# Which PSUM banks the dense matmul units of a fused FFN-attention-FFN kernel rotate through

## The chip, the cores and the metric

The kernel runs on one core of a Trainium2 chip. The metric is the device time of one execution in microseconds (us); the median of the runs is compared.

## The reference

A transformer block with two half-weighted feed-forward layers around the attention, over 2 x 1024 tokens of width 512. The comments are added here.

```python
x = x + 0.5 * ffn(layernorm(x), w1, s1, w2, s2, w3, s3)   # x: (2, 1024, 512), float32
x = x + attention(layernorm(x), wq, wk, wv, wo)           # 32 heads of 16, rotary, causal
x = x + 0.5 * ffn(layernorm(x), w1, s1, w2, s2, w3, s3)   # the same weights

def ffn(x, ...):                    # W1, W3: (1376, 512), W2: (512, 1376), unpacked from 4-bit pairs
    h = silu(x @ W1.T) * (x @ W3.T)
    return h @ W2.T
def attention(x, ...):
    q, k = rotary(x @ wq.T), rotary(x @ wk.T)
    p = softmax(where(causal, q @ k.T * 16 ** -0.5, -1e30))
    return (p @ (x @ wv.T)) @ wo.T
```

The weights of the feed-forward layers come as two signed 4-bit values to a byte, with one scale for 64 values.

## The kernel before

Every product is taken to nearly float32 by splitting both factors into a high part of type float32r and the rest (xh and xl for the activations, gs for the gated values, pairs within a weight slot), and adding high*high, high*low and low*high. So a dense product is a chain of twelve 128x512 matmuls (four for the depth of 512, times three) into one PSUM bank.

**Units.** The 2048 tokens are handled in four chunks of 512. `PASSES` gives sixteen passes: f1 (first feed-forward) and q (queries, keys, values) for the four chunks, then, behind the attention, o (output projection) and f2 (second feed-forward). `stream()` writes one list of units, `ITEMS`, in the order in which all engines work through it. Those on TensorE (PE) are `PE_UNITS`; N[u] is a unit's number in it, from 0 to 432:
- a and b: the two products of one tile of 128 hidden rows (11 tiles to a pass); y: one of three groups of hidden rows times W2, for one of four token tiles; qk, v, o: projections. These are chains of twelve (y of the last group nine).
- turn: four 128x128 transposes of a normalized token tile; prep and prepq: four transposes of weights, in passes 0 and 1 only. TensorE transposes by a matmul with the identity, into a bank too.

**Who empties a bank.** PE adds one to f_ok at the end of a unit; VectorE (DVE) adds one to f_free when it has read the bank for the last time, in the same order of units. For an a unit ScalarE (ACT) first reads the bank (th, tanh, line 1303), then DVE (ub, 1132); for a b unit DVE (gb, 1141), then ACT splits off the high part (gs, 1328) and GpSimd (POOL) the low part (980), which lets y read it (gl_ok). For turn, prep and prepq, ACT copies the high part and DVE subtracts it for the low part (xl 1122, slot 1127). For y DVE adds into the residual (1151). For qk DVE multiplies by cosine and sine (1165 to 1173), POOL adds (985, 986) and makes the low parts (991), and ACT stores them. Each engine works strictly in its own order. In pass 0, DVE, ACT and POOL also unpack the weights (DVE 1084 and 1086, ACT 1273, POOL 975, deq_ok), ahead of the prep units that read them.

**Banks.** `fb` has RING = 7 banks of 128x512; the eighth, `po`, belongs to the attention. The attention's tiles take all seven in turn. Dense units take unit number modulo BANKS = 3, so PE waits, ahead of unit n, for f_free to reach n - 2, which means that unit n - 3 was read out. Shortly before the attention, from unit 237 on, score tiles (`AHEAD`, in the "pre" steps of SCHEDULE) run among the dense units, in banks 3 to 6. The dense units of the first half end with number 264. Behind the attention PE waits until all tiles are read (`FIRST_AFTER`, the first o unit, number 265).

**The end.** The last four y units are written by `last_sums`: the products of hidden tiles 8 and 9 run for three token tiles before the wait for tile 10's low part, those of the fourth behind it.

**Loads.** Weight tiles stand in four SBUF slots. SyncE (SP) reloads a slot when PE has ended the last unit that used it; all its transfers go through one queue of issues, in order.

## Time and profile before

| | us |
|---|---|
| median of three runs (1437.31 to 1445.57) | 1438.16 |
| the profiled execution | 1438.66 |
| its span, first to last instruction | 1436.9 |

The profile is a page on that one execution; a line number is a line of the kernel. PE's mean granted clock is 0.993 of full speed. The dense work ahead of the attention takes the first 588 us or so, the attention runs until about 1018, and the rest is dense again. Of the page's other shares of the span: DVE is busy for 56%, ACT for 36%, POOL for 29%. Matmuls overlap: the profile gives one of 128x512 a duration of 0.39 us, while the next one starts 0.227 us after it. So PE's busy time hides short stalls, and a stall is best read from start to start.

### The profile page before, as it was taken

How to read it: one execution, taken by the hardware profiler on the slowest of the kernel's cores; microseconds unless marked ns; L12 is line 12 of the kernel's file. 1: busy time of each engine (PE TensorE's matmuls, PEld its weight loads, DVE VectorE, ACT ScalarE, POOL GpSimd, SP SyncE). 2: the span in 40 equal slices, each digit the busy share in tenths (PEclk: the TensorE clock that was granted, in tenths of full speed). 3: DMA queues.
4: the chain of work that ended last, by engine and by line, in shares of the span. 5: the costliest groups of instructions: out<-in, count | busy, mean ns of one | idle time of the engine just before them, and what ended most of it. 6: DMA issues, size and time to landing. Idle time of an engine off the chain costs nothing.

```text
span 1436.9 us, 23251 instructions
## 1 busy us (share of the span) xinstructions
PE 1393.1 (97%) x9220; PEld 994.1 (69%) x9220; DVE 806.3 (56%) x1424; ACT 513.5 (36%) x749; POOL 415.3 (29%) x490
## 2 busy tenths in 40 slices
PE   5899999999999999999999999999999999999999
PEld 4677878778888877555455455454687888888887
DVE  5764444552533286589898898895442232443222
ACT  3452221111211110477777767777311121111110
POOL 3441112763111271723322322341221131121111
PEclk9999999999999999799999999999999999999999
DMA  7336986777575685834334346322056667645653
GB/s 267 147 147 263 337 319 244 288 275 238 192 255 212 206 293 181 243 93 112 93 74 112 91 104 145 87 66 91 12 213 229 234 241 245 247 180 189 247 197 126
DMA packets 78155, 270.66 MB, mean 188 GB/s; under 512 B 14624, under 2 KB 26592, under 8 KB 56544
## 3 DMA queue, kind: packets, MB, share of 16 engines
q1 hardware_dynamic: 58272, 225.90, 45.7%
q0 software_dynamic: 9984, 25.44, 6.9%
q10 hardware_dynamic: 9792, 17.83, 3.7%
q8 instruction: 75, 1.23, 0.4%
q14 instruction: 32, 0.26, 0.1%
HBM read 204.11 MB, written 64.49 MB: 187 GB/s over the span
## 4 chain that ended last, share of the span: by engine, by line
PE 86%; DVE 5%; ACT 2%; POOL 2%; issue 2%; ACTq 1%; DMA 1%; POOLq 0%; DVEq 0%
PE fb L1433 41%; PE fb L1503 16%; PE po L1635 10%; PE fb L1591 7%; PE fb L1617 6%; PE fb L1556 3%; DVE max_half L1213 2%; PE fb L1478 1%; ACTq L1348 1%; POOL gs L991 1%; DMA slot<-slots_scratch 1%; PE fb L1576 1%; ACT probs L1373 1%; DVE xn L1116 0%; DVE slot L1127 0%
## 5 line engine op out<-in xcount | busy, mean ns | idle before, releaser
L1433 PE MATMUL fb<-xh,slot 128*128 128x512 f32 (+1 forms) x1664 | 530.6, 393 | 10.2 <-DVE xl L1122 3.2
L1433 PEld LDWEIGHTS fb<-xh,slot 128*128 128x128 f32 (+1 forms) x1664 | 309.7, 186 | 83.7 <-DVE ub L1132 4.6
L1433 PE MATMUL fb<-xl,slot 128*128 128x512 f32 (+1 forms) x832 | 324.6, 390 | 0.0
L1373 ACT ACTIVATE probs<-fb 128x1024 f32<-128x1024 f32 (+1 forms) x276 | 253.0, 940 | 103.0 <-PE fb L1556 62.6
L1213 DVE TENSOR_REDUCE max_half<-fb 128x1 f32<-128x512 f32 (+2 forms) x448 | 261.0, 642 | 34.0 <-PE fb L1591 25.0
L980 POOL TENSOR_TENSOR gs<-gb,gs 128x512 fp32r<-128x512 f32 (+1 forms) x88 | 113.5, 1290 | 531.2 <-ACT gs L1328 531.1
L1503 PE MATMUL fb<-slot,gs 128*128 128x512 f32 (+1 forms) x1020 | 243.8, 394 | 3.4 <-DVE slot L1127 3.4
L1503 PEld LDWEIGHTS fb<-slot,gs 128*128 128x128 f32 (+1 forms) x1020 | 188.5, 188 | 49.0 <-issue 4.4
L1303 ACT ACTIVATE th<-fb 128x512 f32<-128x512 f32 (+1 forms) x88 | 52.5, 596 | 422.6 <-PE fb L1433 417.7
L1433 PEld LDWEIGHTS fb<-xl,slot 128*128 128x128 f32 (+1 forms) x832 | 155.1, 186 | 33.0
L1132 DVE SCALAR_TENSOR_TENSOR ub<-th,fb 128x512 f32<-128x512 f32 (+1 forms) x88 | 60.5, 687 | 205.4 <-ACT th L1303 205.4
L1635 PE MATMUL po<-probs,vq 128*17 128x512 f32 (+3 forms) x1536 | 158.8, 501 | 4.2 <-ACT probs L1373 4.0
L1151 DVE SCALAR_TENSOR_TENSOR y<-fb,y 128x512 f32<-128x512 f32 x96 | 66.1, 690 | 127.5 <-PE fb L1503 121.7
L1617 PE MATMUL fb<-qs,ks 50*128 50x512 f32 (+3 forms) x528 | 120.5, 400 | 3.6 <-DVE gb L1173 1.4
L1141 DVE TENSOR_TENSOR gb<-ub,fb 128x512 f32<-128x512 f32 (+1 forms) x88 | 60.4, 687 | 102.7 <-PE fb L1433 102.3
L1556 PE MATMUL fb<-edge,pick 64*128 64x64 bf16 (+1 forms) x1792 | 111.9, 200 | 0.0
L1213 DVE TENSOR_REDUCE rowmax<-fb 128x2 f32<-128x256 f32 (+2 forms) x192 | 103.4, 594 | 12.2 <-PE fb L1556 9.5
L1591 PE MATMUL fb<-ks,qs 48*128 48x512 f32 (+3 forms) x528 | 107.7, 414 | 1.1 <-ACT probs L1373 0.4
L1591 PEld LDWEIGHTS fb<-ks,qs 48*128 48x128 f32 x528 | 52.3, 189 | 74.2 <-issue 67.7
L1617 PEld LDWEIGHTS fb<-qs,ks 50*128 50x128 f32 x528 | 63.1, 192 | 27.1 <-DVE max_half L1213 10.2
L1433 PE MATMUL fb<-slot,xh 128*128 128x512 f32 x256 | 80.2, 394 | 1.3 <-DVE xl L1122 1.1
L1556 PEld LDWEIGHTS fb<-edge,pick 64*128 64x128 bf16 x1792 | 57.2, 96 | 34.3 <-issue 18.8
(92 smaller groups left out, 1256.8 us busy)
## 6 DMA issues: line engine op xcount, KB each, us to landing
slot<-slots_scratch SPq DMA_DIRECT2D x141, 1024.0 KB, 5.7
slots_scratch<-slot SPq DMA_DIRECT2D x17, 1024.0 KB, 3.9
slots_scratch<-stage SPq DMA_DIRECT2D x8, 1024.0 KB, 10.4
o_scratch<-osb POOLq DMA_DIRECT2D x32, 256.0 KB, 3.4
ks<-kh_scratch SPq DMA_DIRECT2D x44, 128.0 KB, 6.1
qs<-qh_scratch POOLq DMA_DIRECT2D x88, 64.0 KB, 2.5
v_scratch<-va SPq DMA_DIRECT2D x16, 272.0 KB, 2.1
vq<-v_scratch POOLq DMA_DIRECT2D x16, 272.0 KB, 7.4
```

Source lines behind the costliest of these rows:

```text
L980: nc.gpsimd.tensor_tensor(g[0:n, 1, :], gb[k % 2][0:n, :], g[0:n, 0, :].bitcast(F32), ALU.subtract).then_inc(gl_ok, 1)
L1132: nc.vector.scalar_tensor_tensor(out=ub[k % 2][0:r, :], in0=th[k % 2][0:r, :], scalar=1.0, in1=bank(u)[0:r, :], op0=ALU.add, op1=ALU.mult) ...
L1141: nc.vector.tensor_tensor(gb[k % 2][0:r, :], ub[k % 2][0:r, :], bank(u)[0:r, :], ALU.mult).then_inc(f_free, 1)
L1151: nc.vector.scalar_tensor_tensor(out=y[c % 2][:, t, :], in0=bank(u)[:, :], scalar=0.25, in1=y[c % 2][:, t, :], op0=ALU.mult, op1=ALU.add). ...
L1213: nc.vector.tensor_reduce(to, scores, AX.X, ALU.max).then_inc(mx_ok, 1)
L1373: nc.scalar.activation(pr[g % 2][:, 2 * pair:2 * pair + 2, 0:width], banks[:, a:a + 2, 0:width], ACT.Exp, scale=SCALE).then_inc(ex_ok, 1)
L1433: last = nc.tensor.matmul(bank, w, x, start=i == 0, stop=i == len(pairs) - 1)
L1503: last = nc.tensor.matmul(bank(u)[:, :], h, v, start=ht == hts[0] and part == 0, stop=ht == hts[-1] and part == 2)
L1556: return nc.tensor.matmul(cols, pick[i][part][at, :], edge[i][at, :].unsqueeze(1).broadcast_to([ROWS, cols.shape[1], ROWS]), start=False, ...
L1591: last[x] = nc.tensor.matmul(outs[x][:, n, :], qs[q % RINGQ][at, i // HQ, p, i % HQ * P:(i % HQ + 1) * P], ks[q % RINGQ][at, p, half * HAL ...
L1617: last = nc.tensor.matmul(step_bank(g, pair, x)[:, to:to + width], ks[q % RINGQ][at, pair, j * P:(j + 1) * P], qs[q % RINGQ][at, half, pai ...
L1635: last = nc.tensor.matmul(po[32 * h:32 * h + ONES, HALF - width:HALF], vq[q % 2][:, j, h, :], pr[g % 2][:, h, at:at + width], start=j == 0 ...
```

## The change

Dense units get their bank from a table. Up to unit 232, and again from unit 265 on, they rotate through all seven banks. From unit 233 (`BESIDE`, four units ahead of the one beside which the first score tiles run) to 264 they stay in banks 0 to 2. The wait ahead of a unit is for the unit that held its bank last (`DENSE_BEFORE`), so for unit n - 7 in place of n - 3 where seven are used. The first tile in each of banks 3 to 6 waits for the last dense unit there (`DENSE_LAST`). `last_sums` runs all four token tiles ahead of its wait. No matmul, eviction or transfer is added or removed; the engines other than PE have the same instructions and waits in the same order.

```diff
--- before.py
+++ after.py
@@ -458,6 +458,30 @@
                 AT["event", u] = pos
     for i in items:
         AT[ITEMS[i]] = pos
+
+
+
+
+FIRST_AFTER = N["o", PASS["o", 0], 0]
+BESIDE = min(N[ITEMS[i]] for kind, _, items in SCHEDULE if kind == "pre" for i in items if ITEMS[i] in N) - RING + BANKS
+
+
+def dense_banks():
+    of, old, last = [], [], {}
+    at = 0
+    for n in range(len(PE_UNITS)):
+        if n in (BESIDE, FIRST_AFTER):
+            at = 0
+        count = BANKS if BESIDE <= n < FIRST_AFTER else RING
+        of.append(at % count)
+        at += 1
+        old.append(last.get(of[n]))
+        last[of[n]] = n
+    return of, old
+
+
+DENSE_BANK, DENSE_BEFORE = dense_banks()
+DENSE_LAST = {i: max(n for n in range(FIRST_AFTER) if DENSE_BANK[n] == i) for i in range(RING)}
 
 
 QUERIES = {}
@@ -596,7 +620,6 @@
                 pr = [sb(f"probs{i}", [P, 4, HALF], F32, heads) for i in range(2)]
                 osb = [sb(f"osb{i}", [P, HALF], F32, heads) for i in range(2)]
         banks = ctx.enter_context(nc.psum_tensor("fb", [P, RING, CHUNK], F32))
-        fb = [banks[:, i, :] for i in range(BANKS)]
         po = ctx.enter_context(nc.psum_tensor("po", [P, HALF], F32))
 
         f_ok, f_free = sem("f_ok"), sem("f_free")
@@ -632,12 +655,11 @@
         o_out = [sem(f"o_out{i}") for i in range(2)]
         sums_in, inverted, inv_out = sem("sums_in"), sem("inverted"), sem("inv_out")
 
-        FIRST_AFTER = N["o", PASS["o", 0], 0]
         RING_X = LAST_X[PASS["q", 2]]
         LAST_PREP = max(N[u] for u in PE_UNITS if u[0] in ("prep", "prepq"))
 
         def bank(u):
-            return fb[N[u] % BANKS]
+            return banks[:, DENSE_BANK[N[u]], :]
 
         def score_bank(u, x=0):
             return banks[:, BANK_OF["unit", u][x], :]
@@ -1441,8 +1463,8 @@
                     if what in ("a", "b", "qk", "v") and u[1] not in ready:
                         ready.add(u[1])
                         pe.wait_ge(f_free, N["turn", u[1], CT - 1] + 1)
-                    if n >= BANKS:
-                        pe.wait_ge(f_free, n - BANKS + 1)
+                    if DENSE_BEFORE[n] is not None:
+                        pe.wait_ge(f_free, DENSE_BEFORE[n] + 1)
                     if n == FIRST_AFTER:
                         pe.wait_ge(ex_ok, 2 * STEPS)
                         pe.wait_ge(mx_ok, len(UNITS))
@@ -1539,15 +1561,14 @@
 
                     if t == 0:
                         pe.wait_ge(gl_ok, NUMBER["b", m, hts[-2]] + 1)
-                        for to in range(BANKS):
-                            pe.wait_ge(f_free, N["y", m, group, to] - BANKS + 1)
+                        for to in range(CT):
+                            pe.wait_ge(f_free, DENSE_BEFORE[N["y", m, group, to]] + 1)
                             for i, (w, x) in enumerate(products(to, hts[:-1])):
                                 nc.tensor.matmul(bank(("y", m, group, to))[:, :], w, x, start=i == 0, stop=False)
                         pe.wait_ge(gl_ok, NUMBER["b", m, hts[-1]] + 1)
-                    whole = t >= BANKS
-                    pairs = products(t, hts if whole else hts[-1:])
+                    pairs = products(t, hts[-1:])
                     for i, (w, x) in enumerate(pairs):
-                        last = nc.tensor.matmul(bank(u)[:, :], w, x, start=whole and i == 0, stop=i == len(pairs) - 1)
+                        last = nc.tensor.matmul(bank(u)[:, :], w, x, start=False, stop=i == len(pairs) - 1)
                     last.then_inc(f_ok, 1)
 
                 def add_mask(tiles, i, x, part, end):
@@ -1565,6 +1586,8 @@
                             pe.wait_ge(mx_ok, old + part + 1)
                         else:
                             pe.wait_ge(ex_ok, 2 * old + pair[0] + 1)
+                    elif BANK_OF[key][x] >= BANKS:
+                        pe.wait_ge(f_free, DENSE_LAST[BANK_OF[key][x]] + 1)
 
                 def turn_max(u):
                     _, q, half = UNITS[u]
```

In the printed orders, x12 after a row means twelve in a row, and the waits name semaphores, not their values. PE's first units of the program are prep (from deq) and turn (from xn). Before:

```order
L1478 MATMUL fb<-ident,xn0 128x128 [waits norm_ok]
L1478 MATMUL fb<-ident,xn0 128x128 x3
L1456 MATMUL fb<-ident,deq10 128x128 [waits deq_ok]
L1456 MATMUL fb<-ident,deq10 128x128 x3
L1478 MATMUL fb<-ident,xn1 128x128 [waits norm_ok,f_free]
L1478 MATMUL fb<-ident,xn1 128x128 x3
L1478 MATMUL fb<-ident,xn0 128x128 [waits norm_ok,f_free]
L1478 MATMUL fb<-ident,xn0 128x128 x3
L1478 MATMUL fb<-ident,xn1 128x128 [waits norm_ok,f_free]
```

The same place of PE in the changed kernel (its lines are numbered 22 higher):

```order
L1500 MATMUL fb<-ident,xn0 128x128 [waits norm_ok]
L1500 MATMUL fb<-ident,xn0 128x128 x3
L1478 MATMUL fb<-ident,deq10 128x128 [waits deq_ok]
L1478 MATMUL fb<-ident,deq10 128x128 x3
L1500 MATMUL fb<-ident,xn1 128x128 [waits norm_ok]
L1500 MATMUL fb<-ident,xn1 128x128 x3
L1500 MATMUL fb<-ident,xn0 128x128 [waits norm_ok]
L1500 MATMUL fb<-ident,xn0 128x128 x3
L1500 MATMUL fb<-ident,xn1 128x128 [waits norm_ok]
```

Nothing moved; the three turns no longer wait for a bank. Elsewhere in the dense stretches the f_free wait stays and only its value falls.

The end of the program on PE, `last_sums`: gs2 and gs3 hold hidden tiles 8 and 9, gs4 tile 10. Before:

```order
L1545 MATMUL fb<-slot0,gs2 128x512 [waits f_free]
L1545 MATMUL fb<-slot0,gs2 128x512 x2
L1545 MATMUL fb<-slot0,gs3 128x512 x3
L1550 MATMUL fb<-slot2,gs4 128x512 [waits gl_ok]
L1550 MATMUL fb<-slot2,gs4 128x512 x2
L1550 MATMUL fb<-slot2,gs4 128x512 [waits f_free]
L1550 MATMUL fb<-slot2,gs4 128x512 x2
L1550 MATMUL fb<-slot2,gs4 128x512 [waits f_free]
L1550 MATMUL fb<-slot2,gs4 128x512 x2
L1550 MATMUL fb<-slot0,gs2 128x512 [waits f_free]
L1550 MATMUL fb<-slot0,gs2 128x512 x2
L1550 MATMUL fb<-slot0,gs3 128x512 x3
```

And in the changed kernel:

```order
L1567 MATMUL fb<-slot0,gs2 128x512 [waits f_free]
L1567 MATMUL fb<-slot0,gs2 128x512 x2
L1567 MATMUL fb<-slot0,gs3 128x512 x3
L1571 MATMUL fb<-slot2,gs4 128x512 [waits gl_ok]
L1571 MATMUL fb<-slot2,gs4 128x512 x2
L1571 MATMUL fb<-slot2,gs4 128x512 [waits f_free]
L1571 MATMUL fb<-slot2,gs4 128x512 x2
L1571 MATMUL fb<-slot2,gs4 128x512 [waits f_free]
L1571 MATMUL fb<-slot2,gs4 128x512 x2
L1571 MATMUL fb<-slot2,gs4 128x512 [waits f_free]
L1571 MATMUL fb<-slot2,gs4 128x512 x2
```

Six matmuls of the fourth token tile moved ahead of the wait for gl_ok.

## Rows read from the trace of the kernel before

**Rows 1.** The page's busy times: us, share of the span, instructions.

```profile
PE 1393.1 (97%) x9220; PEld 994.1 (69%) x9220; DVE 806.3 (56%) x1424; ACT 513.5 (36%) x749; POOL 415.3 (29%) x490
```

**Rows 2.** Waits of PE, 0 to 500 us: total us, times, longest.

```profile
PE fb L1433 <- DVE ub L1132: 3.0, 6, 0.5
```

**Rows 3.** The same from 1018 us to the end.

```profile
PE fb L1433 <- DMA slot<-slots_scratch: 0.8, 1, 0.8
```

**Rows 4.** Timeline of PE: start us, us, what, count, [idle before <-releaser].

```profile
82.08 0.60 PE L1456 MATMUL fb<-ident,deq 128*128 128x128 f32 x4
82.75 0.39 PE L1433 MATMUL fb<-xl,slot 128*128 128x512 f32 x1
...
160.45 1.03 PE L1471 MATMUL fb<-ident,packed 128*128 128x128 f32 x8
162.01 0.50 PE L1433 MATMUL fb<-xh,slot 128*128 128x512 f32 x1 [0.53 <-DVE ub L1132]
162.35 0.39 PE L1433 MATMUL fb<-xl,slot 128*128 128x512 f32 x1
...
453.83 0.50 PE L1433 MATMUL fb<-xh,slot 128*128 128x512 f32 x1 [0.54 <-DVE ub L1132]
```

**Rows 5.** Chain that ended last, 0 to 200 us: start us, us, what.

```profile
20.81 4.47 PE fb L1433 x12
...
89.04 2.74 PE fb L1433 x12
...
157.62 3.00 PE fb L1433 x12
...
176.97 2.93 PE fb L1503 x12
```

**Rows 6.** Timeline of PE at its first turns.

```profile
15.09 1.06 PE L1478 MATMUL fb<-ident,xn 128*128 128x128 f32 x4
17.38 1.97 PE L1478 MATMUL fb<-ident,xn 128*128 128x128 f32 x8 [1.24 <-DVE xl L1122]
```

**Rows 7.** Timeline of PE and POOL in pass 0, 76 to 91 us.

```profile
76.04 1.03 PE L1478 MATMUL fb<-ident,xn 128*128 128x128 f32 x8
...
77.66 0.66 PE L1456 MATMUL fb<-ident,deq 128*128 128x128 f32 x4 [0.58 <-DVE y L1151]
...
79.54 0.39 PE L1433 MATMUL fb<-xl,slot 128*128 128x512 f32 x1
...
89.47 1.04 POOL L975 TENSOR_TENSOR deq<-deq,scales 128x512 f32<-128x512 f32 x1 [1.10 <-ACT deq L1273]
```

**Rows 8.** Timeline of PE at the value units of pass 2.

```profile
272.41 0.39 PE L1433 MATMUL fb<-slot,xl 128*128 128x512 f32 x1
273.94 0.73 PE L1433 MATMUL fb<-slot,xh 128*128 128x512 f32 x2 [1.14 <-DVE xl L1122]
```

**Rows 9.** Chain that ended last, 296 to 330 us.

```profile
297.48 1.29 POOL th L985
...
319.37 1.78 ACTq L1348
...
326.05 4.15 PE fb L1433 x17
```

**Rows 10.** Chain behind the attention.

```profile
1085.25 9.38 DMA slot<-slots_scratch
...
1425.17 4.36 PE fb L1545 x18
```

**Rows 11.** Stretch by engine: us, busy and count of PE, PEld, DVE, ACT, POOL; PEclk, DMA.

```profile
594.00:607.60 13.60, 13.60 (x96) 7.31 (x96) 7.91 (x16) 6.85 (x9) 12.85 (x20) 0.50 0.75 154
```

**Rows 12.** Chain in the attention's first steps.

```profile
604.23 1.84 PE po L1635 x8
...
608.08 0.98 PE po L1635 x8
...
610.65 0.98 PE po L1635 x8
```

## The prediction

> **What bounds the kernel now.** I read the busy times of the page first. PE is busy for 97% of the span and no other engine for more than 56% [rows 1], so only PE's stalls can be won; the matmuls themselves stay as they are. Next I read PE's waits, once for the dense part ahead of the attention and once for that behind it. Ahead of it, many short waits end with a DVE eviction; the plainest kind is a first-product chain that waits for the ub of the unit three before it, six times [rows 2]. Behind it no wait for an eviction is long enough for the list; the longest wait there is for a weight slot [rows 3]. So nearly all there is to win lies in the first 500 us. A wait for f_free can be of two sorts, though, and the view doesn't tell them apart: for a free bank, which the change ends, or for the data that this same eviction wrote (a weight slot, xl), which it doesn't. I told them apart by unit number, and read each stall from start to start in PE's timeline. Last I read the chain of waits, to see where PE is behind DVE, ACT or POOL anyway.
>
> **How a stall is measured.** Without one, the second matmul of a chain stands 0.67 us behind the start of four transposes (82.08 to 82.75), and four further transposes take 0.43 us more (1.03 less 0.60) [rows 4]. So behind the eight at 160.45 it would stand at 161.55. It stands at 162.35: 0.80 us, ended by the ub of the unit three before [rows 4].
>
> **The change part by part.**
>
> (a) That pattern (a unit, two transposing units, then the unit that needs the first one's bank) comes five times: in pass 0 at 26.67, in pass 1 at 162.01, 194.23 and 202.52, in pass 5 at 453.83 (the second and the last stand in [rows 4]). 5 x 0.80 = 4.0 us.
>
> (b) In pass 1, four y units start just behind the eviction that frees their bank; such a chain takes 2.93 us from the end of the transposes, against 2.74 where nothing waits; I take 0.17 for each. Two a units take 3.00, which is 0.22 more than such a chain needs with the fill behind transposes. One y unit at 385 loses 0.17 too [rows 5]. 4 x 0.17 + 2 x 0.22 + 0.17 = 1.3 us.
>
> (c) The first turns. The third turn waits from 15.95 (0.86 behind the start of the one at 15.09, four transposes at half clock) to 17.38 for the bank [rows 6]. Without that, the last two turns end 1.4 us earlier, but their ACT and DVE evictions queue behind those of the earlier ones, and the first chain could start at 19.83 in place of 20.81. The chain that starts there takes 4.47 us, against 2.74 later, since about eight of its twelve matmuls run at half clock [rows 5]. I expect the clock to rise at the same moment, so that ten of them do: two times 0.2 us is lost. 0.98 - 0.41 = 0.57 us; ends 0 and 1.4.
>
> (d) Pass 0, 66 to 92 us. Behind the eight transposes at 76.04 the next unit and the chain behind it would have their second matmul at 76.04 + 0.67 + 2 x 0.43 = 77.57, and have it at 79.54 [rows 7]; two y units ahead lose 0.17 and 0.27. That is 2.4 us of bank waits. PE would then come upon the unpacking: the prep unit that now starts at 91.62 needs POOL's product that starts at 89.47 and lands at 90.51 [rows 7]. If that doesn't move, 1.1 us is kept; if all moves, 2.4. In that stretch DVE and ACT wait twice for PE (DVE 0.86 us ahead of a gb), so some of it moves: following their order I get 0.9 us for this product. Kept: 2.0 us.
>
> From 40 to 60 us PE has bank waits as well (43.68, 51.80), yet right behind each it needs a low part that DVE writes 1.4 us after the freeing one. There the unpacking on DVE and ACT sets the pace, and I count nothing.
>
> (e) The value units of pass 2. The last matmul of the chain before starts at 272.41, and the next one could follow 0.23 behind it, at 272.64; it starts at 273.94 [rows 8]. That is 1.3 us, with the slower second matmul (0.1) and a short wait at 269.79 (0.1) together 1.5. The low part that freed this bank is needed as data only at 279.5, and from 297.48 on POOL starts from a PE result, so the gain goes on: 1.5 us.
>
> (f) From 297.48 to 326.05 the chain runs over POOL, ACT's stores and DVE [rows 9]. PE has four stalls there (304.24, 305.80, 313.41, 317.25, together about 3.2 us). The last ends with a low part of xl, that is data, whose time hangs on that chain and not on PE. So the banks give nothing up to 317.25. Only the chain at 326.05, which waits for the bank of the first a unit behind ACT's stores, gives 0.6 us.
>
> (g) Behind the attention: 0.17 and 0.33 at the turns of pass 10, 0.16 at those of pass 14, 0.17 at 1312.44: 0.8 us. A further 0.2 at 1082.70 is lost again: the slot for 1094.67 is issued at 1085.25 behind sixteen small loads on SP's queue and takes 9.38 us [rows 10].
>
> (h) The end. PE runs 18 + 18 matmuls without a stall, the first half in 4.36 us [rows 10]. Now it is 24 + 12, with the same last matmul: nothing won. The first three outputs come 1.4 us later than now and meet the fourth's: 0.1 us lost.
>
> (i) The added waits of the first score tiles are for units that were read out 10 us before. The evictions keep their order. PE may run seven units ahead and never needs that many.
>
> Sum: 4.0 + 1.3 + 0.6 + 2.0 + 1.5 + 0.6 + 0.8 - 0.1 = 10.7 us. The profiled execution took 1438.66 us (span 1436.9 and 1.8 around it); it becomes 1427.9. The median of the runs shown is 0.5 lower, so I say 1427.4. With the ends of (c) and (d), and (e) and (f) at nothing or full, the sum lies between 7.1 and 12.0: 1426.1 to 1431.1.
>
> **The clock.** After 590.5 us the granted clock is 0.50 for 17 us, although PE is busy for all of the stretch from 594 to 607.6 [rows 11]; that followed PE gaps of 1.4, 0.3 and 0.4 us around the first score steps. A score step takes 3.85 us there (604.23 to 608.08) and 2.57 behind it (608.08 to 610.65) [rows 12]. The dense stretches with all the stalls above have full clock from 24 us on. So I count no clock gain in them, and let the low stretch stand, since the gaps ahead of it are none of the banks'.
> The Trainium skill, page "TensorE: Matmul & The Clock Gate", section "A second HAM failure mode: psum-queue depth-cycling", says that short PE idles between groups that cycle through PSUM banks can make the clock swing between its two levels. By that rule the dense stalls would cost clock too, and the change would win more than their sum; the trace disagrees for these stalls, with full clock granted through all of them.
>
> **The rivals.**
> 1. The stalls come back as data waits. For it: (d) and (f) show that DVE, ACT and POOL are close behind PE in passes 0 and 3. Against it: from pass 1 on the slots land 4 us or more ahead of use and DVE is mostly waiting for PE. If (c) to (f) give nothing and half of (a) is lost: 10.7 - 4.7 - 2.0 = 4.0 us, 1434.2. A low-clock stretch one third longer ends there too.
> 2. The low-clock stretch goes away. The program reaches it 10 us earlier, and the gaps may fall otherwise. It is worth at most half of 17 us; by the step times, 1 - 2.57/3.85 = a third of it, 5.7 us less what ACT's stores hold back, say 5: 1422.4.
> 3. Slower. The mechanism: a matmul start to start of 0.227 us grows when PE's output goes to seven banks in turn. Some 3550 dense matmuls would now do so. It cancels the gain at 10.7/3550 = 3.0 ns each and makes the kernel 1% slower at 7.1 ns. Against it: among the score tiles PE already changes between banks 0 to 2 and 3 to 6, with the same 0.227. At 8 ns: 1427.4 + 28 = 1455.
> 4. The change doesn't do what it says, for instance since f_free counts in order and a late eviction holds all later ones. Then DVE's order sets PE's pace and the time stays at 1438. Against it: at 162.01 DVE has long nothing else to do.
>
> **How the numbers follow.** My forecast 0.62, rival 1 0.21, rival 2 0.11, rival 3 0.03, rival 4 0.03. The predicted time is 1427.4. The range goes from just below rival 2 to just above rival 1, 1421.5 to 1435.0, and leaves out rivals 3 and 4 and some tails: 1 to 2 in 10. A change of 1%, 14.4 us, is about what a measurement of this kernel can tell from none. Faster by over 1% means below 1423.8: rival 2 and little of the forecast, 0.13. Slower: 0.03. Within 1%: 0.84.
>
> **What would show it.** Right: no PE stall at the five places of (a) (the chain 0.67 or 1.10 us behind the start of the transposes), all ub waits of [rows 2] gone but perhaps those for data, the chain at 45.16 earlier by 1.4 us only, the prep unit of 91.62 at about 88.3, the first a unit of pass 4 (now 317.25) at 308.9 (0.6 + 4 x 0.8 + 2.0 + 1.1 + 1.5 earlier), the start of the attention 10 us earlier, its length the same. Wrong: (a) if a wait for gl_ok or a slot stands where the bank wait was; (d) if PE waits longer for POOL's product; (e) if the chain at 297.48 moves by less than the value units; the whole if the attention is longer or shorter by over 1 us, which would be the clock, or if 96 matmuls in a row take more than 21.8 us.

## The result and the profile after

The changed kernel takes 1435.4 us by the median of 20 executions (1427.7 to 1440.7), the kernel before, run in turn with it, 1443.8: a ratio of 0.9943, interval 0.9926 to 0.9961. It is 0.57% faster, within 1%, as forecast; but the time lies 8.0 us above the predicted 1427.4 and 0.4 above the range. The profiled execution took 1437.28 us, with a mean granted clock of 0.982 against 0.993 before. Three executions of the kernel before, of those run beside the experiments, took 1768 to 2164 us at a clock of 0.56 to 0.71 and are in none of the figures.

The page, PE's share of it against [rows 1]:

```profile
PE 1397.4 (97%) x9220; PEld 999.4 (70%) x9220; DVE 806.9 (56%) x1424; ACT 513.8 (36%) x749; POOL 415.5 (29%) x490
...
PEclk9999999999999999899999999988999999999999
```

PE is busy for 4.3 us more than before with the same 9220 matmuls, so some of them ran at a lower clock. PE's waits (us in total, times, longest), first some of those from 0 to 500 us, then the one from 1018 us to the end, against [rows 2, 3]:

```profile
PE fb L1525 <- DVE slot L1149: 3.7, 2, 1.9
PE fb L1500 <- DVE xn L1138: 2.8, 2, 2.4
PE fb L1455 <- DVE xl L1144: 2.4, 1, 2.4
PE fb L1455 <- issue: 2.3, 1, 2.3
...
PE fb L1455 <- DMA slot<-slots_scratch: 1.1, 1, 1.1
```

No wait for a ub is left. What is left ends with data: a slot that DVE wrote, xn, xl. PE's timeline at places that the prediction named, against [rows 4, 8]:

```profile
101.11 1.64 PE L1525 MATMUL fb<-slot,gs 128*128 128x512 f32 x6
104.63 2.53 PE L1525 MATMUL fb<-slot,gs 128*128 128x512 f32 x6 [1.89 <-DVE slot L1149]
...
158.34 1.03 PE L1493 MATMUL fb<-ident,packed 128*128 128x128 f32 x8
159.13 0.48 PE L1455 MATMUL fb<-xh,slot 128*128 128x512 f32 x1
159.44 0.40 PE L1455 MATMUL fb<-xl,slot 128*128 128x512 f32 x1
...
267.05 0.62 PE L1455 MATMUL fb<-slot,xh 128*128 128x512 f32 x2
...
310.30 0.76 PE L1455 MATMUL fb<-xh,slot 128*128 128x512 f32 x1 [2.33 <-issue]
...
445.87 1.03 PE L1500 MATMUL fb<-ident,xn 128*128 128x128 f32 x8
446.66 0.48 PE L1455 MATMUL fb<-xh,slot 128*128 128x512 f32 x1
```

The second matmul stands 1.10 us behind the start of the eight transposes (158.34 to 159.44), where it stood 1.90 behind [rows 4]. At 104.63 and 310.30 PE waits for data in one long piece. And the clock, in a table by stretch (columns as in [rows 11]):

```profile
101.00:105.10 4.10, 2.21 (x12) 1.56 (x11) 2.39 (x3) 2.45 (x3) 1.28 (x1) 1.00 0.55 226
105.10:108.50 3.40, 3.40 (x12) 2.72 (x11) 0.69 (x1) 0.45 (x1) 0.00 (x0) 0.50 0.75 308
...
309.90:313.30 3.40, 3.00 (x7) 2.46 (x8) 1.49 (x3) 0.00 (x0) 2.44 (x3) 0.50 0.87 314
930.00:958.50 28.50, 27.17 (x315) 13.86 (x314) 25.72 (x46) 21.55 (x28) 14.47 (x13) 1.00 0.32 82
958.50:979.00 20.50, 20.50 (x165) 10.35 (x167) 11.88 (x24) 9.15 (x11) 1.57 (x3) 0.50 0.18 56
```

At about the end of each of those two waits the clock goes to half, 1.2 GHz, for 3.4 us. (Such a change to half clock is called a fall below.) The trace of before has none between 24 and 590 us; another execution of the same kernel, `ctl_before`, has one at 46.0, behind idle times of 1.27 and 0.83 us. A third fall here, at 43.7 behind a data wait of 1.65 us, costs nothing in the end: the 1.6 us that it takes are missing again from the data wait ahead of unit 23. And at 958.5 comes a fall of 20.5 us which the trace of before doesn't have.

Where the time of the profiled execution went, by the starts of units in PE's timeline, matched one by one with those of before (its first unit starts 0.19 us later). Bank waits removed ahead of the attention: 10.6 us. Lost behind the wait at 104.63: 1.76. Behind that at 310.30: 1.41. So unit 233, four units ahead of the first score tiles, starts 7.2 us earlier (487.81 for 495.04), and the first step of the attention 7.0, where I expected 10. It then takes 6.9 us longer, by the stretch at 958.5. Behind it 1.1 us are won. 10.6 - 1.8 - 1.4 - 6.9 + 1.1 = 1.6, less the 0.19 of the start is the 1.4 by which the spans differ.

### The profile page after: what moved, and what is told of

It is laid out like the page before. It is cut to its first block, busy times and chain, and to the rows that moved or that the text cites. A ratio compares the mean times of both kernels' runs of the same rounds, so it can differ in the third digit from the quotient of the medians.

```text
span 1435.5 us, 23249 instructions
## 1 busy us (share of the span) xinstructions
PE 1397.4 (97%) x9220; PEld 999.4 (70%) x9220; DVE 806.9 (56%) x1424; ACT 513.8 (36%) x749; POOL 415.5 (29%) x490
## 3 DMA queue, kind: packets, MB, share of 16 engines
q8 instruction: 75, 1.23, 0.4%
## 4 chain that ended last, share of the span: by engine, by line
PE 88%; DVE 5%; ACT 2%; issue 2%; POOL 1%; DMA 1%; ACTq 0%; DVEq 0%; POOLq 0%
PE fb L1455 42%; PE fb L1525 16%; PE po L1658 10%; PE fb L1614 7%; PE fb L1640 7%; PE fb L1577 3%; DVE max_half L1235 2%; PE fb L1500 1%; DMA slot<-slots_scratch 1%; PE fb L1599 1%; DVE xn L1138 1%; ACT probs L1395 1%; DVE slot L1149 1%; PE fb L1493 0%; DVE xl L1144 0%
## 5 line engine op out<-in xcount | busy, mean ns | idle before, releaser
L1577 PEld LDWEIGHTS fb<-edge,pick 64*128 64x128 bf16 x1792 | 57.8, 98 | 35.7 <-issue 20.5
L1640 PEld LDWEIGHTS fb<-qs,ks 50*128 50x128 f32 x528 | 63.0, 192 | 27.4 <-DVE max_half L1235 10.7
```

Of the source, the lines that this page charges most:

```text
L1577: return nc.tensor.matmul(cols, pick[i][part][at, :], edge[i][at, :].unsqueeze(1).broadcast_to([ROWS, cols.shape[1], ROWS]), start=False, ...
L1640: last = nc.tensor.matmul(step_bank(g, pair, x)[:, to:to + width], ks[q % RINGQ][at, pair, j * P:(j + 1) * P], qs[q % RINGQ][at, half, pai ...
```

## The experiments

Two theories at first. **A**: the bank terms of the sum are right, and the rest of the result is the time that PE spends at half clock, which changes from one execution to the next. **B**: the gain itself is smaller, since PE runs into data waits (rival 1). Within A, **A1** says that an idle time of PE makes the clock fall behind it, **A2** that the low stretches come by themselves or with the kind of work. **M** comes later: with more banks, bank wait and data wait run together into one idle time, and its length decides. Each run left one trace besides its times, so what is read from unit starts rests on one execution of each kernel. All kernels, with the median, the mean granted clock over their executions, and the ratio to the kernel before on the same chip:

| kernel | executions | median us (lowest to highest) | clock | ratio, 95% interval |
|---|---|---|---|---|
| ctl_before | 12 | 1444.9 (1435.7 to 1450.3) | 0.989 | 1.0015, 0.9988 to 1.0042 |
| ctl_after | 12 | 1431.3 (1429.8 to 1440.1) | 0.990 | 0.9943, 0.9921 to 0.9964 |
| after_again | 12 | 1433.7 (1430.3 to 1442.9) | 0.986 | 0.9944, 0.9920 to 0.9967 |
| ahead | 12 | 1432.7 (1427.7 to 1439.2) | 0.988 | 0.9952, 0.9927 to 0.9976 |
| four | 12 | 1432.4 (1426.7 to 1443.7) | 0.989 | 0.9937, 0.9911 to 0.9964 |
| pass0 | 12 | 1432.4 (1428.9 to 1439.2) | 0.992 | 0.9939, 0.9917 to 0.9961 |
| fill | 6 | 1428.1 (1423.8 to 1430.6) | 0.992 | 0.9910, 0.9880 to 0.9939 |
| fill_first | 7 | 1432.8 (1427.8 to 1437.4) | 0.989 | 0.9930, 0.9905 to 0.9955 |
| fill_step | 6 | 1429.2 (1427.2 to 1434.4) | 0.991 | 0.9910, 0.9885 to 0.9934 |
| fill_all | 6 | 1426.8 (1424.3 to 1427.2) | 0.995 | 0.9885, 0.9863 to 0.9907 |
| before_step | 12 | 1437.5 (1435.8 to 1440.8) | 0.994 | 0.9968, 0.9949 to 0.9986 |
| merge | 12 | 1439.3 (1438.0 to 1452.0) | 0.992 | 0.9988, 0.9966 to 1.0011 |
| split | 6 | 1428.7 (1425.4 to 1431.7) | 0.993 | 0.9904, 0.9879 to 0.9930 |
| two | 12 | 1431.9 (1424.6 to 1439.5) | 0.990 | 0.9930, 0.9907 to 0.9953 |
| merge105 | 10 | 1445.7 (1437.2 to 1451.9) | 0.990 | 1.0010, 0.9985 to 1.0036 |
| split_step | 6 | 1425.7 (1422.7 to 1430.3) | 0.994 | 0.9896, 0.9865 to 0.9928 |

**The two kernels again, execution by execution (ctl_before, ctl_after, after_again).** No edit.

> The kernel before, unchanged, so that each of its executions is listed with its granted clock. Theory A (the bank terms of the sum are right; what moves the time from one execution to the next, and took the rest of the gain in the profiled one, is how long PE runs at half clock): the executions fall into two groups near 1438 and 1445 us, the slower one with a mean clock lower by about 0.007 (a stretch of 20 us at 0.50 inside the attention, 6.9 us), and a line of time against clock goes through both. Theory B (the gain itself is smaller, since PE comes upon data waits): the clock does not tell the two groups apart.

> The changed kernel, unchanged. Theory A: 1427 to 1440 us, each time read off from its mean clock (about 1428 at 0.990, 1438 at 0.982), and at an equal mean clock 8 to 11 us less than the kernel before. Theory B: at an equal mean clock only 4 to 6 us less.

> The changed kernel once more, beside the others on the same chip: 1431 to 1435 by the median, mean clock 0.986 to 0.990, a low stretch at 105 us.

The time follows the clock. A straight line through 114 executions of the kernel before (these and those that ran beside the other kernels) gives 1442.75 us at a mean clock of 0.990 and 10 us more for each 0.01 less, and what is left over scatters by 1.4 us. 65 of them lie below 1443.5 us and 49 above, 44 of these with a clock of 0.985 to 0.988. A line of its own through the 44 executions of the changed kernel (the 20 of the comparison, `ctl_after`, `after_again`) gives 1431.45. At an equal clock the change is worth 11.3 us, with a standard error of 0.4; the expectation had 8 to 11. Theory A holds and B falls: the sum said 10.7. But the mean clock of the changed kernel is 0.9871, that of the one before 0.9903, and 0.0033 less clock is 3.3 us (standard error 0.7). So over all these executions the means differ by 8.3 us (1442.4 and 1434.1) and not by 11.3.

**Banks ahead of the attention alone; four banks (ahead, four).**

```diff
-        count = BANKS if BESIDE <= n < FIRST_AFTER else RING
+        count = BANKS if BESIDE <= n else RING      # ahead; last_sums as before
+        count = BANKS if BESIDE <= n < FIRST_AFTER else 4     # four
```

> Seven banks only ahead of the attention; behind it three, and the old order of the last sums. Theory A: the attention starts 7 to 10 us earlier than in the kernel before (7.2 in the profiled execution of the changed kernel), and the stretch from the end of the attention to the end of the program is as long as before, 418.5 us. Against the changed kernel that is 0.8 to 1.1 us more, if the terms (g) and (h) are right; if the seven banks cost matmuls time (rival 3), this kernel would be faster than the changed one.

> Four banks in place of seven for the dense units on both sides. By the terms of the sum: (a), the pattern of two transposing units between, needs one bank more and no more than that, and so do the turns of (c) and the units of (b), (e) and (g). So all but a part of (d) should be there: the attention starts within 0.5 us of the changed kernel's start when the clock is the same, and the time is that of the changed kernel, 1431 at a mean clock of 0.990. Rival: the gain comes from PE running several units ahead, and with four banks half of it is lost, 1436 at 0.990.

In `ahead` unit 265, the first behind the attention, starts 64.29 us ahead of unit 295, as before (64.31), and 63.49 in the changed kernel: 0.8 us for this part of (g), as costed, and no sign of rival 3, by which `ahead` would be the faster of the two. The span as a whole can't tell 1 us. At a clock of 0.990 `four` takes 1431.8, the changed kernel 1431.45: one bank more does all that is to be measured. In pass 1, from the a unit 77 to the b unit 110, which holds three of the stalls of (a) and most of (b), it takes 53.63 us, as the changed kernel does; before it was 56.82.

**Needless work in the data waits (fill).** `fill(k)` puts k transposes of the identity into `po`, which nothing reads before it is cleared; the edits here and below are cut down to the lines that matter.

```diff
+                    fill({('a', 0, 3): 12, ('a', 4, 0): 18}.get(u, 0))
+                            if u == ("y", 0, 1, 0) and ht == hts[2]:
+                                fill(14)
```

> The changed kernel with PE given needless transposes of the identity into po, which nothing reads before it is cleared, just ahead of three data waits: 12 ahead of the a unit at 43.5, 14 in the y unit at 104.6, 18 ahead of the a unit at 310.3 (0.11 us each; the idle times there were 1.65, 1.89 and 2.33 us). Theory A, that a PE idle of 1.6 us and more at a data wait lets the clock fall to 0.50 for 3.4 us behind it: those three low stretches are gone, the chains behind the second and third are each 1.4 to 1.6 us shorter, and the attention starts 3 us earlier than in the changed kernel, at 577 to 578. Rival A2, that these stretches come by themselves: they stand as before, and the start stays at 580.5. Theory B, that the data is late and the clock is not the matter: no change, as the data wait ends when it ended.

PE's timeline in it, ahead of the a unit of pass 4:

```profile
307.42 2.13 PE L1455 MATMUL po<-ident 128*128 128x128 f32 x18
309.84 0.47 PE L1459 MATMUL fb<-xh,slot 128*128 128x512 f32 x1 [0.29 <-issue]
310.15 0.40 PE L1459 MATMUL fb<-xl,slot 128*128 128x512 f32 x1
```

The data comes when it came (309.84 for 310.30, PE being 0.3 us ahead at unit 142), so the wait is one for data. But the three low stretches are gone, and from the value unit at 267 to the b unit of pass 4 it takes 45.9 us in place of 47.5. It is the idle time that costs clock there, as A1 says. A new fall comes at 62.3, behind a wait of 1.88 us that was not filled, and takes 1.6 us, as much as the missing one at 105 gives. So PE's first score of the attention starts at 578.6 us, 2.0 earlier than in the changed kernel (580.6; 582.8 in `ctl_after`), where I expected 3.

**Where the long stretches come from (fill_first, fill_step, fill_all, before_step).** In `fill_first` a `fill(11)`, eleven transposes ahead of `pe.wait_ge(f_free, FIRST_AFTER)`; in `fill_step` and `before_step`:

```diff
+                                if (g, pair, x) == (139, 1, 1):
+                                    for _ in range(10):
+                                        nc.tensor.matmul(po[0:ONES, 0:P], zero[:, 0:ONES], pick[0][0][:, :], start=False,
+                                                         stop=False, tile_position=(0, 0))
                                 free_bank(x, "step", g, pair)
```

> The changed kernel with 11 needless transposes into po (1.2 us) just ahead of PE's wait at the first step of the attention, where it was idle for 1.38 us before the granted clock fell to 0.50 for 13.7 us in every trace. Theory A1 (that idle time makes the clock fall): the low stretch at 583 us is gone, the first half quad takes 13 to 14 us instead of some 20, and the kernel is 4 to 5 us faster at the same course of the rest, about 1430 by the median. Rival A2 (the low stretch belongs to the kind of work there, the narrow score matmuls with their gaps of 0.3 to 0.5 us, not to this idle time): it stands, perhaps some us later, and the time stays at 1434 to 1435.

> The changed kernel with 10 needless matmuls of zero weights, added onto po (128 columns each, 0.6 to 1.1 us), in the gap of 1.23 us inside the scores of step 139, where PE waits for the maxima of a score tile; in some executions the clock was at 0.50 for 6.8 or 20.5 us behind this gap, in others not at all. Theory A1 (this gap starts the low stretch, and whether it does is what parts the executions into those near 1428 and those near 1437 us): no low stretch starts there, the executions lie closer together, 1427 to 1433, median near 1430, mean clock 0.988 to 0.991. Rival A2 (the low stretch comes by itself): median and spread as for the changed kernel, up to 1440.

> The kernel before with the ten zero matmuls in the gap of step 139 and nothing else. Theory A1 (this one gap, by whether the clock falls behind it, parts the executions of the kernel before into 1438 and 1446 us): no execution above 1442, median 1438 to 1439, mean clock 0.992 to 0.995. Rival: two groups as before, near 1438 and 1446.

> Needless work in all gaps of PE of over 1.2 us that the traces of the changed kernel show in its dense parts and ahead of the half-clock stretches: 14, 12, 10, 14, 14 and 18 transposes ahead of the chains at 20.0, 43.5, 52.8, 63.1, 104.6 and 310.3, 11 at the start of the attention, 10 zero matmuls in step 139, 10 transposes at 1093.8. Theory A: mean clock 0.995 or more, executions close together at 1419 to 1424 us (1431.3 at a clock of 0.990 less 3 to 4 for the dense parts, 5 for the attention's start and what is left). Theory B (the data waits hold the time whatever the clock does): 1430 or more.

`fill_first`, by stretch: the low one begins 3.5 us later, it does not go.

```profile
583.00:586.50 3.50, 1.92 (x14) 0.61 (x14) 1.80 (x3) 1.34 (x4) 0.55 (x2) 1.00 0.98 366
586.50:596.70 10.20, 9.54 (x76) 5.79 (x78) 5.23 (x11) 5.59 (x8) 9.45 (x12) 0.50 0.68 182
```

At full clock PE now waits 2.08 us for ACT's exps until 587.16, and the clock falls in that wait. From unit 233 to the end of the attention it takes 521.1 us, in `four` and `ahead`, with 13.7 us at half (it is 17.1 in the trace of before), 522.5 and 521.5. The low clock costs little here, since PE waits for ACT (exps and stores) either way: from the first exps to the score matmul that they release it is 6.0 us, at full clock nearly to the end, and 5.7 in `four`, nearly all of it at half. So rival 2's 5 us were not to be had by this. Whether an idle time makes this fall stays open: here it came in one, in `fill_all` (below) with none of over 0.35 us ahead of it, which is A2.

The gap in step 139 is another matter. The kernel before has it too, in the profiled execution at 966.76 and without a fall behind it (958 to 986 us):

```profile
958.00:965.70 7.70, 7.53 (x93) 3.72 (x85) 6.60 (x10) 5.85 (x8) 4.24 (x3) 1.00 0.10 34
965.70:986.20 20.50, 19.36 (x221) 9.99 (x221) 18.84 (x37) 14.15 (x19) 2.69 (x4) 1.00 0.34 97
```

In 20.5 us 221 matmuls run here, in the changed kernel's row above, at 0.50, 165. With the gap partly filled (`fill_step`, timeline) no low stretch starts behind it:

```profile
957.56 0.73 PE L1644 MATMUL po<-pick,zero 128*17 128x128 bf16 x10
958.87 0.38 PE L1648 MATMUL fb<-qs,ks 50*128 50x256 f32 x2 [0.58 <-DVE rowmax L1237]
```

And the 12 executions of `before_step` all lie between 1435.8 and 1440.8, while of 114 without the ten matmuls 49 lie above 1443.5. If nothing had changed, twelve in a row below would come (65/114)^12 of the time, about one in 850. Over all traces, the fall is there in 6 of the 14 with the gap open (for 6.8, 10.2 or 20.5 us) and in none of the 4 with it partly filled. So this one idle time of 1.23 us, by whether the clock falls behind it, makes the upper group. The banks don't touch it: it is 1.23 or 1.24 us with three, four and seven; the trace of before that I worked from had missed the fall, that of after had it.

`fill_all` had the highest clock, 0.995, and the closest times, but 1426.8 and not 1419 to 1424: the fall at the start of the attention stood (580.2, 17.1 us), and I had counted 5 us for that and what is left.

**Is it that the stalls run together (split, merge, pass0)?**

```diff
+        count = BANKS if 15 <= n < 26 or 50 <= n < 60 or 148 <= n < 162 else RING    # split
+        count = RING if 148 <= n < 162 else BANKS     # merge; last_sums as before
+        count = BANKS if n < 77 else RING     # pass0
+        of.append(min(range(count), key=lambda i: last.get(i, -1)))     # the bank used longest ago
```

> Seven banks as in the changed kernel, but three for units 15 to 25 (38 to 57 us), 50 to 59 (94 to 115 us) and 148 to 161 (286 to 311 us), so that ahead of the three data waits PE's idle time is again in several pieces. By my terms these banks gave nothing there but 0.3 us. Theory M (with seven banks the pieces run together into one idle time of 1.65, 1.9 and 2.3 us, and it is this that lets the clock fall): the low stretches at 43.5, 105 and 310 us go or get rare, from the value unit at 267 us to the b unit at 314.6 it takes 46.0 us as in the kernel before (46.15), not 47.5, and the mean clock rises by 0.002 to 0.003 over the changed kernel's: 1429 to 1431 us. Rival M2 (the low stretches don't hang on how the idle time is cut): they stand, 47.5 us and 1431 to 1435.

> The other way round: three banks everywhere as in the kernel before, seven only for units 148 to 161, ahead of the a unit that waits for data at 317.25. Theory M: PE comes there up to 3 us earlier and waits in one piece of 2.3 to 3 us; the clock falls behind it in most executions, and from the value unit at 273.94 to the b unit at 320.09 it takes 47.5 us in place of 46.15: a part of the change that makes the kernel slower, by 1.4 us. If the clock does not fall: 46.0 us, no change. Rival (more banks also bring the data earlier): 44 to 45 us.

> Three banks for units 0 to 76 (pass 0, to 144 us), seven behind. My terms (c) and (d) and the first 0.8 of (a), 3.4 us together, should be missing, and the low stretches at 43.5 and 105 us rarer. Unit 76 starts at 143.6 to 144.6 as in the kernel before, the attention starts 7 us earlier than in it, and at a mean clock of 0.990 the time is 1434 to 1435 (the changed kernel 1431.3, the kernel before 1442.8). Rival (the data waits of pass 0 eat its gain anyway): 1431 to 1432 at 0.990, no loss against the changed kernel.

In `split` PE's wait ahead of pass 4 is in two pieces again, 0.51 us at 307.67 and 1.18 at 311.89; none of the three low stretches is there (one at 63.3 is), and from the value unit to the b unit of pass 4 it takes 46.4 us. Its median is 1428.7, with fewer of the banks, but its ratio's interval overlaps that of the changed kernel, and at a clock of 0.990 it takes 1431.7, the same: what it may gain is clock. `merge` has the wait in one piece of 2.26 us:

```profile
317.27 0.47 PE L1455 MATMUL fb<-xh,slot 128*128 128x512 f32 x1 [2.26 <-issue]
```

but here the clock did not fall, and the time from value unit to b unit is 46.2 us, no change. So the banks there gain nothing, as (f) said, but a long wait need not cost clock: of ten waits of 1.95 to 3.00 us at this place, over all traces, three have a fall behind them and seven have none, the one of 3.00 us in `four` among these. Where this wait is in pieces (six traces) there is no fall; three of ten against none of six is no proof. And pieces are no safeguard: at 43 us the fall came in seven of eight traces with one idle time of 1.65 us, and in three of eight with two, of 1.2 to 1.3 and 0.8. The expectation of a fall "in most executions" was a miss. `pass0` loses 4.4 us at equal clock (1435.9 at 0.990; I had expected 1434 to 1435), which is (c), (d) and the first 0.8 of (a), 3.4, and some. Yet its median is no worse than the changed kernel's, since its clock is higher, 0.992. So in pass 0 the seven banks won some 4 us of stalls, and the executions show next to none of it. The traces place only 1.7 us of the loss there, at 105 us; the rest no run places, and the fall of step 139, which comes or not in either kernel, is mixed into it.

**0.2 us of idle time more or less (two, merge105).** In the y unit that waits at 105 us:

```diff
+                                fill(2)      # two: ahead of the wait for the slot
+        count = RING if 50 <= n < 60 else BANKS     # merge105; last_sums as before
```

> The changed kernel with only 2 needless transposes (0.22 us) in the y unit that waits for its slot at 104.6. In the six traces with four or seven banks there this idle time was 1.86 to 1.89 us, and the clock was at 0.50 for 3.4 us behind it in all six; in the six with three banks there it was 1.66 to 1.71 us, and the clock stayed at 1.00 in all six. Theory M (the length of this one idle time decides): idle 1.66 us, no low stretch at 105, the prep unit behind it (unit 59) 1.5 us earlier relative to unit 56. Rival (not the idle time but PE's earlier arrival or the banks): the low stretch stands.

> The kernel before with seven banks only for units 50 to 59. Theory M: the wait of 0.17 us for a bank ahead of the y unit is gone, the idle time at 108 us grows from 1.66 to 1.86 us, and the clock falls behind it for 3.4 us: unit 76 starts 1.4 to 1.7 us later, relative to unit 47, than in the kernel before (52.0 us). Taking a stall away makes it slower. Rival: no low stretch, 52.0 us.

PE's timeline in the kernel before:

```profile
108.14 1.19 PE L1503 MATMUL fb<-slot,gs 128*128 128x512 f32 x4 [1.66 <-DVE slot L1127]
```

in `merge105`:

```profile
107.86 1.99 PE L1525 MATMUL fb<-slot,gs 128*128 128x512 f32 x6 [1.88 <-DVE slot L1149]
```

and in `two`:

```profile
102.86 0.38 PE L1455 MATMUL po<-ident 128*128 128x128 f32 x2
104.87 1.65 PE L1532 MATMUL fb<-slot,gs 128*128 128x512 f32 x6 [1.62 <-DVE slot L1149]
```

The stretch behind the wait, in `merge105`:

```profile
109.00:112.40 3.40, 3.40 (x12) 2.71 (x11) 1.73 (x4) 0.60 (x1) 0.00 (x0) 0.50 0.62 253
```

and in `two`:

```profile
104.80:108.20 3.40, 3.33 (x17) 2.77 (x18) 1.28 (x3) 0.60 (x1) 0.00 (x0) 1.00 0.75 308
```

Both as theory M said. Taking one bank wait of 0.17 us out of the kernel before makes unit 76 start 53.69 us behind unit 47 in place of 52.02: 1.67 us slower. Two needless transposes take it back: 12 matmuls in 3.4 us at 0.50, 17 (with four transposes among them) at 1.00. Over all traces, eight with 1.86 to 1.89 us of idle time at this place have the fall and eight with 1.62 to 1.71 don't. At the like unit at 62 us it is not so: of eleven waits of 1.86 to 1.91 us three have it (and of six of 1.67 to 1.72 none). The times don't show the 1.7 us: `two` is at 1431.9 against 1433.7 for `after_again` on the same chip, `merge105` at 1.0010 of the kernel before, each ratio uncertain by 0.0025 and with the fall of step 139 in it.

**A version that beats both (split_step).** `split` with the ten matmuls of `fill_step`.

> A version that should beat both: three banks in the three stretches ahead of data waits (units 15 to 25, 50 to 59, 148 to 161), seven elsewhere, and the ten zero matmuls in the gap of step 139. Theory A and M: no low stretch in the dense parts at 43, 105 and 310 nor behind the gap in the attention; 1425 to 1430 us, close together, median 1427.5. Rival: as the changed kernel, 1431 to 1435 with executions up to 1440.

1425.7 us, ratio 0.9896 (0.9865 to 0.9928); on the same chip `after_again` 0.9944 (0.9920 to 0.9967). The two intervals overlap from 0.9920 to 0.9928, but each of its six executions lies below all twelve of `after_again` (1430.30 the highest, 1430.32 the lowest). One part of the expectation was a miss: with three banks there, the clock still fell at 42.1, between waits of 1.18 and 0.83 us. At 105, 310 and in step 139 it didn't; by stretch:

```profile
103.20:106.60 3.40, 3.33 (x17) 2.76 (x18) 1.26 (x3) 0.60 (x1) 0.00 (x0) 1.00 0.75 308
...
960.00:980.00 20.00, 19.32 (x196) 8.95 (x188) 17.62 (x33) 13.90 (x17) 0.93 (x2) 1.00 0.44 134
```

## Why the prediction was right in its sum and wrong in its time

**The terms.** By the unit starts, each against the same unit before: (a) the five stalls gave 0.77, 0.77, 0.79, 0.78 and 0.79, and the unit behind each another 0.04: 4.1 for 4.0. (b) 1.2 for 1.3. (c) 0.94 for 0.57: the chain did start earlier, and the clock took nothing of it back in that trace. 40 to 60 us: nothing, as costed. (d) 2.0 for 2.0, the prep unit of 91.62 at 88.02, foreseen at 88.3. (e) 1.6 for 1.5. (f) PE came to the first a unit of pass 4 1.4 us earlier still and waited that much longer, nothing for nothing; the bank at 326.05 gave 0.5 for 0.6. (g) 1.1 for 0.8; the 0.25 at 1082.70 was lost again at the slot, as said. (h) nothing for -0.1: the end is now 24 and 12 matmuls,

```profile
1423.83 5.68 PE fb L1567 x24
1429.51 2.76 PE fb L1571 x12
```

(chain that ended last, against [rows 10]). (i) free. Together 11.6 in this trace and 11.3 over all executions, for 10.7.

**Two steps failed**: the level that the sum starts from, and the clock. The time is 8.0 us above the predicted one; the gain by the medians is 8.4 us for 10.7, which is 2.3 of the 8.0, and the level is the rest. One alone would not have done it: without the loss of clock, 3.3 us, the time would be 1432.1; from the right level, the range would end at 1440.6.

**The clock.** The step is "I count no clock gain in them, and let the low stretch stand". I had asked only whether the stalls of before cost clock, found that they didn't, and left it at that. I should have asked what the change makes of them. Two of my own steps say it: (d) and (f) let PE arrive earlier at data that comes no earlier, so a bank wait and a data wait become one longer idle time. In (f) I costed that at nothing; it costs 1.4 us at 310 in three traces of ten. At 105 us a bank wait of 0.17 us goes, which stands in no term of the sum, the data wait behind it grows from 1.66 to 1.88 us, and the fall that follows costs 1.7 us in every trace. It shows in my own signs: the first a unit of pass 4 came at 310.30 and not at 308.9, and the attention was longer by over 1 us, "which would be the clock". Over all executions the changed kernel loses 3.3 us by the clock. The part at 105, 1.7 us by the unit starts, is shown to come from the longer wait; for the rest that is argued and not shown. "The dense stretches with all the stalls above have full clock" was true of that one trace, and not of `ctl_before`. That the gain in stalls came out near the sum is no luck, term by term; that the class was right in spite of both misses is a matter of the wide margin to 1%.

The Trainium skill, page "TensorE: Matmul & The Clock Gate", section "A second HAM failure mode: psum-queue depth-cycling", speaks of short idles of PE between groups of matmuls that let the clock swing. The rows disagreed and still do, for the bank waits of pass 1 and later, idle times of some 0.5 us: no trace has a fall behind one, and `split` holds its clock at 105 and 310 with short waits put back. In pass 0 three traces can be read that way, with a fall at 42 to 46 us behind a bank wait of 1.2 to 1.3 us and a data wait (`ctl_before`, `pass0`, `split_step`). The section above it on that page, "HAM oscillation — how this bites in real kernels", tells of waits for a DMA, after which the next group of matmuls starts at the low clock. The traces agree in kind, with a wait of 1.88 us at 105 us for a slot that DVE writes; it is shorter than the 3 to 5 us of the page's example.

**The level.** 5.6 us of the 8.0 are not the change's at all. I took 1438.16, the median of the three executions shown, for the kernel before; in the 20 of the comparison it was 1443.8. Two of the three came from the lower group, and the profiled one too. The third, 1445.57, was in plain sight, 7.4 us above the median: two thirds of the whole sum. What parts the two groups is the fall in step 139, as `before_step` shows. A spread of such a size in the times asks for a range that covers it, and mine gave it no place.

**The rivals.** 1 (data waits eat the stalls) gave nearly the right time, 1434.2, for the wrong reason; its last sentence, on more low clock, was nearer, though its sum doesn't come out: a third of 17 us more at half clock costs 1.9 us by the step times used for rival 2, and ends at 1429.3. 2 did not come; 3 is out, in pass 15 an a unit of twelve matmuls takes 2.72 us from its start to the next unit's with seven banks (1385.26 to 1387.98) as with three (1386.61 to 1389.33); 4 is out by the waits view.

**Open.** Why the same idle time of 1.88 us costs clock always at 105 us and seldom at 62, and 3.00 us at 310 in one trace not, no run here settles. The traces show only that the places hang together: in each of the eleven with a wait of 1.86 to 1.91 us at 62, the clock fell either at 43 (eight) or at 62 (three), never at both or neither. Other places have other measures: an idle time of 1.70 to 1.72 us behind the attention, at 996 to 1016 us, has a fall behind it in ten of 18 traces, and `fill_step` has one at 538.6 with no idle time over 0.25 us ahead of it. Nor was it tried what ends the low stretch of step 139 after 6.8 us in some executions and 10.2 or 20.5 in others.

## What to carry to other kernels

A removed stall ahead of late data doesn't only fail to pay: it can make the next wait longer, and PE can lose its clock in the longer one. Here 1.88 us in place of 1.66 did so at one place, and the many stalls that were not followed by late data paid in full. So list, for each stall that goes, the next data wait behind it, and try needless matmuls there (or the old short stall). Before forecasting a change of under 1%, look at the mean clock and the spread of the executions: compare at equal clock, and take the level from many.

## What the hardware showed that I had not expected

- 0.2 us of idle time decides on 1.7 us: the fall at 105 us came in 8 of 8 traces with 1.86 to 1.89 us of idle, in 0 of 8 with 1.62 to 1.71.
- One idle time of 1.23 us in a span of 1437 parts the executions of one kernel into two groups, with medians of 1439.4 and 1446.5 us, and ten matmuls of 0.07 us, with zero weights, end that.
- The low stretch in the first steps of the attention comes in all 18 traces (6.8 to 17.1 us), also with no idle time over 0.35 us ahead of it (`fill_all`), and costs little, since PE waits for ACT there at either clock.
- Transposes of the identity, 0.11 us each, kept the clock at 1.00 through the waits at 105 and 310 us (`fill`, `fill_all`).
- A low stretch of 3.4 us costs 1.6 us at 43 and 62, 1.7 at 105 and 1.4 at 310; the one at 43 is paid back by a shorter data wait.
